# A 32-round attention kernel: seventh values ahead of the last transposes, third and fourth weight pieces split later, first output weights and delta placed anew

**Profile.** One profiled execution on the slowest core, in us unless ns is written; L12 is line 12 of the kernel. 1 busy time (PEld: TensorE's weight loads), 2 busy tenths in 40 slices (PEclk: granted clock), 3 DMA queues, 4 the chain that ended last, 5 costly groups with the idle time before them and its releaser, 6 DMA issues.

```text
span 1365.0 us, 31346 instructions
## 1 busy us (share of the span) xinstructions
PE 1291.4 (95%) x7602; PEld 1039.2 (76%) x7602; DVE 782.3 (57%) x1537; ACT 632.1 (46%) x1723; POOL 666.2 (49%) x718
## 2 busy tenths in 40 slices
PE   3879999998999999998999999998999999999898
PEld 2668888887887788887887878887788888888655
DVE  7656555556665555556666555656665555655422
ACT  4434554444464444444554444445555444454311
POOL 3454455555444545654445455554545655544500
PEclk9889999999999999999999999999999999999999
DMA  7865666686666666676766665566766655555511
GB/s 235 263 186 152 176 170 169 170 230 167 198 198 160 170 167 175 168 210 178 198 200 169 169 180 154 162 193 199 215 191 181 178 157 161 165 161 144 167 39 62
DMA packets 361775, 238.42 MB, mean 175 GB/s; under 512 B 309794, under 2 KB 314530, under 8 KB 356291
## 3 DMA queue, kind: packets, MB, share of 16 engines
q1 hardware_dynamic: 258336, 149.86, 37.9%
q0 software_dynamic: 24832, 67.27, 17.4%
q10 hardware_dynamic: 78530, 20.62, 6.6%
HBM read 220.79 MB, written 14.68 MB: 173 GB/s over the span
## 4 chain that ended last, share of the span: by engine, by line
PE 80%; DVE 5%; issue 5%; ACT 4%; ACTq 3%; DMA 1%; POOL 1%; DVEq 0%; SPq 0%; POOLq 0%
PE psum L1056 17%; PE psum L1071 15%; PE psum L1041 10%; PE psum L1006 6%; PE psum L1007 6%; PE psum L1008 6%; PE psum L1112 4%; PE psum L1113 4%; PE psum L1114 4%; PE psum L1073 2%; ACT probs_sb L546 2%; PE psum L1157 2%; ACTq L539 2%; PE psum L1124 2%; PE psum L1016 1%
## 5 line engine op out<-in xcount | busy, mean ns | idle before, releaser
L411 POOL DMA_INDIRECT vv_sb<-v,rows_now_sb x512 | 545.6, 1066 | 228.3 <-issue 123.7
L831 DVE CUSTOM_DVE_ANT_0 sc_sb<-psum,mask_sb 128x544 f32<-128x544 f32 x256 | 184.9, 722 | 319.0 <-PE psum L1073 298.0
L558 ACT COPY pT_sb<-psum 128x640 f32<-128x640 f32 x256 | 176.6, 690 | 300.0 <-PE psum L1041 161.9
L1056 PE MATMUL psum<-vv_sb,pT_sb 128*128 128x128 f32 x2048 | 278.2, 279 | 4.5 <-DVE o_nat_sb L923 4.5
L1071 PE MATMUL psum<-kT_sb,qT_sb 128*128 128x512 f32 x512 | 266.5, 603 | 15.7 <-DVE bias_sb L831 11.5
L1056 PEld LDWEIGHTS psum<-vv_sb,pT_sb 128*128 128x128 f32 x2048 | 250.9, 193 | 9.3 <-DVE o_nat_sb L923 8.0
L546 ACT ACTIVATE probs_sb<-sc_sb,bias_sb 128x544 f32<-128x544 f32 x256 | 192.8, 753 | 107.8 <-DVE bias_sb L831 107.8
L1041 PE MATMUL psum<-ident_sb,probs_sb 128*128 128x128 f32 x1280 | 192.6, 282 | 16.9 <-ACT probs_sb L546 16.9
L1073 PEld LDWEIGHTS psum<-kT_new_sb,qT_sb 128*128 128x128 f32 x512 | 98.4, 192 | 124.5 <-issue 124.5
L393 POOL TENSOR_SCALAR varr_sb<-ssq_sb 128x10 f32<-128x10 f32 x32 | 7.0, 218 | 366.2 <-ACT qrope_sb L500 366.0
L1006 PE MATMUL psum<-w_hi_sb,x_hi_sb 128*128 128x512 f32 x384 | 160.0, 417 | 14.5 <-DVE w_lo_sb L670 14.5
(11 more groups left out here) (128 smaller groups left out, 1728.1 us busy)
## 6 DMA issues: line engine op xcount, KB each, us to landing
kT_sb<-kT SPq DMA_DIRECT2D x1552, 32.0 KB
wq_in_sb<-wq SPq DMA_DIRECT2D x32, 1024.0 KB, 6.8
kT_sb<-kT ACTq DMA_DIRECT2D x496, 32.0 KB
x_in_sb<-xT SPq DMA_DIRECT2D x32, 256.0 KB
vv_sb<-v,rows_now_sb POOLq DMA_INDIRECT x512
acc_sb<-stream SPq DMA_DIRECT2D x32, 256.0 KB
stage_sb<-wo SPq DMA_DIRECT2D x8, 1024.0 KB, 6.7
stream<-acc_sb SPq DMA_DIRECT2D x32, 256.0 KB, 3.3
```

Of the source, the lines that this page charges most:

```text
L411: po.indirect_dma_start(out=vv[:, b, c, :], out_offset=None, in_=t["v"], in_offset=bass.IndirectOffsetOnAxis(ap=rows_now[:, b, c:c + 1], a ...
L558: nc.scalar.copy(pT[:, j % 2, :], psum[:, 512 * PT:512 * PT + PCOLS]).then_inc(s["pt_sb"], 1)
L831: nc.vector.tensor_tensor_reduce(out=sc[:, i % 2, :], in0=psum[:, 512 * SC:512 * SC + KEYS], in1=mask[:, i // GH % 2, :], scale=-SCALE, sc ...
L1056: ins = mm(bank(O)[:, D * (j % HALF):D * (j % HALF + 1)], pT[:, j % 2, P * c:P * (c + 1)], vals, start=(c == 0), stop=(c == CH))
```

**Timings so far.**

| what | before |
|---|---|
| time, median of 3 (lowest to highest) | 1369.74 us (1366.66 to 1371.1) |
| profiled execution: time, span | 1366.81 us, 1365.0 us |
| TensorE matmul busy, instructions | 1291.4 us (95%), 7602 |
| VectorE / ScalarE / GpSimd busy | 782.3 / 632.1 / 666.2 us |
| mean granted TensorE clock | 0.989 |
| chain that ended last | PE 80%, DVE 5%, issue 5%, ACT 4% |
| DMA | 238.42 MB, mean 175 GB/s |
| loads of the delta (`wq_in` from `wq`) | 32 of 1024 KB, 6.8 us from issue to landing |

**Computes.**

```python
# x: (32, 32, 512); 32 query heads, 8 key heads, D = 128; 512 cached keys + 32 new ones per batch
q, k, v = x @ Wq.T, x @ Wk.T, x @ Wv.T               # then rmsnorm and rope on q and k
k_all = concat([k_cache[block_table], k]); v_all = concat([v_cache[block_table], v])
o = softmax(mask(q @ k_all.T * SCALE)) @ v_all
x = x + o @ Wo.T
x = x + einsum('bct,bcd->bdt', x, weights[condition])
dW = einsum('i,ijk->jk', scale * wscale, wq) + dot(scale, wzp)     # 32 integer matrices 512 x 512
x = x + x @ (weight + dW).T + b
x = x + (x @ B_sel.T) @ A_sel.T
```

**Change tried.** In a round, TensorE multiplies the seventh pair's values ahead of the eighth pair's transposes and not behind the query transposes. Piece 3 of new projection weights is split after the end of the round and not at position 7; at position 3 VectorE subtracts piece 2 behind the rope work of that position and not ahead of it. In the first round the first two pieces of output weights are split at position 7 and not 5, the delta is added at the round's end and not at position 8, and SyncE loads the second half of the output weights ahead of the first keys of the next round and not behind them and the second delta.

```diff
-W_AT = ({1: (0, 1), 3: (2,), 7: (3,)}, {1: (4, 5)})
+SEAM = PAIRS + 2
+W_AT = ({1: (0, 1), 3: (2,), SEAM: (3,)}, {1: (4, 5)})
-FIRST_WO_AT = {5: (0, 1), SEAM: (2, 3)}
+FIRST_WO_AT = {7: (0, 1), SEAM: (2, 3)}
...
 # SyncE
             load_output_weights(0, 0)
             load_deltas(0)
-            load_round(2, 2, 0, 1, store=False, load=False, early=((load_output_weights, 0, 1),))
+            load_round(2, 2, 0, 1, store=False, load=False, first=((load_output_weights, 0, 1),))
...
 # ScalarE, end of round_
                     exponentials(n + 1, 0)
+                for piece in weights.get(SEAM, ()):
+                    act.wait_ge(s[f"w_part{piece // HALVES}"], 16 * new)
+                    split_weights(piece)
...
 # VectorE, round_
-                    if i == (PAIRS if first else 1):
-
-                        if not first:
-                            v.wait_ge(s["dw_done"], n)
-                        v.wait_ge(s["wq_loaded"], 16 * (n + 1))
-                        wflat = wT[:].rearrange("p k n -> p (k n)")
-                        nc.vector.scalar_tensor_tensor(wflat, wq_in[:], dscale[:, bass.ds(n, 1)], wflat, ALU.mult, ALU.add).then_inc(s["dw_done"], 1)
+                    if i == 1 and not first:
+                        v.wait_ge(s["dw_done"], n)
+                        take_delta(n)
                     if i == 7:
                         low_outputs(n, 0)
-                    for piece in weights.get(i, ()):
-                        v.wait_ge(s["w_hi_done"], new * (3 * HALVES) + (piece + 1))
-                        split_weights(piece)
...
                         multiply(n + 1, 0, rope)
                         add(n + 1, 0)
+                    for piece in weights.get(i, ()):
+                        v.wait_ge(s["w_hi_done"], new * (3 * HALVES) + (piece + 1))
+                        split_weights(piece)
...
                 low_outputs(n, 1)
+                for piece in weights.get(SEAM, ()):
+                    v.wait_ge(s["w_hi_done"], new * (3 * HALVES) + (piece + 1))
+                    split_weights(piece)
+                if first:
+                    take_delta(n)
+
+            def take_delta(n):
+                v.wait_ge(s["wq_loaded"], 16 * (n + 1))
+                wflat = wT[:].rearrange("p k n -> p (k n)")
+                nc.vector.scalar_tensor_tensor(wflat, wq_in[:], dscale[:, bass.ds(n, 1)], wflat, ALU.mult, ALU.add).then_inc(s["dw_done"], 1)
...
 # TensorE, round_
                     if i == PAIRS:
+                        values(n, PAIRS - 2)
                         transpose_probs(n, PAIRS - 1)
                         if not last:
                             queries(n + 1)
                             new_keys(n + 1, first)
                     if i == PAIRS + 1 and not last:
                         scores(n + 1, 0)
-                    if i >= 2:
+                    if i >= 2 and i != PAIRS:
                         values(n, i - 2)
```

More of the change, by code:

```diff
@@ L55 @@
 HALVES = 2
-W_AT = ({1: (0, 1), 3: (2,), 7: (3,)}, {1: (4, 5)})
+SEAM = PAIRS + 2
+W_AT = ({1: (0, 1), 3: (2,), SEAM: (3,)}, {1: (4, 5)})
 KEYS_AT = {0: range(0, 6), 1: range(6, 11), 2: range(11, 16)}
-SEAM = PAIRS + 2
 WO_AT = {2: (0, 1), SEAM: (2, 3)}
-FIRST_WO_AT = {5: (0, 1), SEAM: (2, 3)}
+FIRST_WO_AT = {7: (0, 1), SEAM: (2, 3)}
 WAVES = TILES // WAVE
```

**Estimate beforehand.** The prediction took TensorE, busy 95% of the span, to bound the kernel. Round ends +6 us, new weights -3 us and first round +8 us summed to +11 us, 1381 us, range 1370 to 1391 us.

**Outcome.** The edit cost 1.2% of the run time.

The changed kernel takes 1384.58 us (median; 1383.7 to 1385.72) against 1368.4 us before: a ratio of 1.0117, 95% interval 1.0096 to 1.0138, or 16.2 us more. The profiled execution took 1384.98 us (span 1383.1 us).

The account below looks back on a forecast made before the run.

Parts of the forecast that it names:

- Round ends: At about 30 ordinary round ends, 0.7 us of wait for the second copy replaces 0.46 us for exponentials: +6 us.
- New weights: In three rounds with new weights, moved pieces save about 4.5 us each, a late delta returns 3.5 us: -3 us.
- First round: In rounds 0 and 1, a later split saves 6 us, but late keys delay round 1's third scores: +8 us.

**Why the prediction was right.**

The time forecast was 1381 us, within 1370 to 1391 us, and slower; measured were 1384.6 us. The main cause lies in two places where TensorE is made to wait. At 30 round ends the scores of the next round came to wait 0.84 us for the copy of their queries, in exchange for 0.46 us of wait for the exponentials: rounds grew by 0.47 us, about 14 us in all. And in the first round SyncE, which issues in order, held back two sets of keys, so TensorE stood still for 13.16 and 7.95 us, and rounds 0 and 1 grew by 9.6 us, since other waits there went. The later split of new weights won 11.4 us and hid part of this.

- **Round ends: mechanism right, size wrong (+6 us forecast, about +14 us measured).** Forecast was that the seventh values had covered the copy of the queries out of PSUM, and that 0.7 us of wait would replace 0.46 us. The copy began 0.63 us after the start of its transposes and took 0.69 us, as forecast, but ended at 609.98 us, and the scores began at 610.32 us: these 0.34 us from the end of one engine's work to the start of the next were left out of the sum. The Trainium skill, Perfetto Trace Analysis, section "Summary: the profiler window per engine type", lists the propagation of the semaphore as hidden from the profile behind a VectorE instruction; this gap agrees with that, and TensorE's load of the queries as weights, recorded from 610.31 us, lies behind it. After the wait, the first scores also take 1.12 us in place of 1.02 us. So 0.38 us of wait and about 0.09 us of slower start make the 0.47 us. With the seventh values put back alone, ordinary rounds went from 38.98 back to 38.51 us and the kernel took 1365.9 us; with the eighth values also moved, between the transposes and the scores, the wait was gone and it took 1360.5 us.
- **New weights: the gain was right, the return was not (-3 us forecast, -11.4 us measured).** Forecast was a gain of 4.5 us in each of three rounds and a return of 3.5 us, since the delta that shares the fourth piece's staging tile is loaded later and VectorE waits for it. The wait was there: the delta's load was issued at 657.76 us and VectorE stood 4.94 us until it came. But its end cost TensorE only 0.54 us, and 1.15 and 0.17 us in the other two rounds. The forecast took 6.8 us from issue to landing, where VectorE had the delta 5.3 us after the issue, and it put nearly the whole delay on TensorE, which before had 1.1 us to spare there (the mask done at 656.79 us, the scores that need it at 657.93 us). Rounds 7, 15 and 23 took 119.7 us together before and after: where each had waited 1.12 us for the query copy of its first scores, it now waits the 0.84 to 0.89 us of a round end and then behind the delta. With this part of the change alone the kernel took 1356.3 us.
- **First round: right (+8 us forecast).** The split of the output weights at position 7 saves the wait at position 6, and round 0 was 8.0 us shorter; then SyncE holds the first keys of round 1 back, since the load of the second half of the output weights, now ahead of them, waits for that split. The keys were issued at 74.89 us (forecast about 77 us) and let the scores begin at 85.42 us (87.5 us); the second, behind the delta's new place, were issued at 98.53 us (98 us), and the scores of round 1 that were forecast for 109 us began at 108.58 us. Rounds 0 and 1 together grew by 9.6 us, and by 9.2 us with the seventh values put back. With the load of the second half of the output weights moved behind the first keys, the wait of 13.16 us went and that for the second keys stayed at 8.08 us; with the first delta also put back, that one went as well: 1371.2 and 1364.0 us.
- **Not forecast: rounds 9 and 17.** They grew by 5.2 us beyond the round ends. ScalarE issued its key loads in rounds 9 and 17 5.7 us after the start of its last cast, against 5.2 and 4.5 us before and 2.0 us in round 10; TensorE then waited 1.92 and 2.03 us for exponentials, against 1.30 and 0.67 us, which is 2.0 us of the 5.2. The other 3.2 us came behind these waits: in the next 4 us the granted clock was 0.57 and 0.64, where it was 1.00 before, and TensorE needed 6.09 us up to its next scores in place of 4.45 and 4.49 us. With the seventh values put back, or the first round put back, or only one load of the first round moved, these two rounds were 5.0 to 6.6 us shorter together, with waits of at most 1.45 us; so it hangs on no one of these edits, and why ScalarE's loads come latest in the changed kernel stays open.

The two wrong sizes, about 8 us too little at the round ends and 8.4 us too little gain from the new weights, cancel, so that the total fits is partly luck. Forecast were 11 us more (from 1369.74 us), measured 16.2 us more (from 1368.4 us); rounds 9 and 17, which the forecast did not have, are 5.2 us.

**What to carry to other kernels.**

Work that stands between a transpose and its reader hides the copy between them; before it is moved to fill one wait, count the whole way of the copy, its start, its length and the hand-over at both ends, and put something else in the gap (here the eighth values, with which an ordinary round fell from 38.98 to 38.27 us). On an engine that issues loads in a fixed order, a load with a late wait is priced by what stands behind it, and not by itself. Two changes that share a tile or a queue are best measured apart: one part of this one was worth 11.4 us and was buried by the other two.

**What the runs showed of the hardware.**

After long waits TensorE ran at the lower of its two clock levels, 1.2 GHz: in the changed kernel scores took 2.04 and 2.07 us after waits of 13.16 and 7.95 us, where 1.02 us is usual, with a granted clock of 0.50, and after waits of 1.92 and 2.03 us the next 4 us had means of 0.57 and 0.64. The fall can come late: with one load of the first round moved, scores after a wait of 2.65 us still took 1.10 us, and the granted clock was 0.50 from 2 to 4 us after their start. After a wait of 0.84 us scores took 1.12 us, and after one of 1.45 us, with the first round put back, the next 4 us had a granted clock of 1.00.

Rounds 9 and 17 are the first of an inner loop that ScalarE's program enters anew. The profile's instruction-loading queue made five transfers in 16 us of each of them, in the kernel before and in the changed one, and none in the same stretch of round 10. The Trainium skill, Runtime: NRT & Kernel Launch, section "Instruction fetch mechanics", states that a taken branch to code outside the engine's small buffer stops the engine until that code is fetched. The place agrees with it; what sets the length, 4.5 and 5.2 us in one kernel and 5.7 us in another, no run here shows.
